# State matmuls in four quadrants, the first four block rows mirrored by column, and a new order of work, in a graph layer with a Mamba-2 block

**Profiler page.** The page is one execution under the profiler, slowest core; times in us unless marked ns, Lnnn a source line. Parts: engine busy times, 40 slices in busy tenths (PEclk is TensorE's granted clock), DMA queues, the critical chain, the costliest instruction groups (busy, mean ns, idle before and its releaser), DMA issues.

```text
span 192.8 us, 3405 instructions; the slowest of 8 cores (188.5 to 192.8 us)
## 1 busy us (share of the span) xinstructions
PE 158.7 (82%) x1000; PEld 99.7 (52%) x1000; DVE 135.1 (70%) x431; ACT 121.5 (63%) x313; POOL 80.4 (42%) x116
## 2 busy tenths in 40 slices
PE   0000097979999999999999999996999999999984
PEld 0000053544654665445453666563767767578874
DVE  0521857166858898342983699899999899968881
ACT  2140435374965998124598859997978897884830
POOL 7800413202333357222012144518394677369831
PEclk9999999999999999999999999999999999999995
DMA  4999999999999630000003000300003010031011
GB/s 92 307 164 315 336 307 288 307 329 315 342 269 352 228 113 3 2 0 0 0 0 82 3 0 2 85 2 0 3 0 78 7 54 2 10 79 54 3 54 54
DMA packets 11473, 22.38 MB, mean 116 GB/s; under 512 B 1216, under 2 KB 4416, under 8 KB 11456
## 3 DMA queue, kind: packets, MB, share of 16 engines
q1 hardware_dynamic: 11456, 22.17, 38.6%
HBM read 19.55 MB, written 1.05 MB: 107 GB/s over the span
## 4 chain that ended last, share of the span: by engine, by line
PE 33%; DVE 21%; DMA 15%; ACT 14%; issue 7%; POOL 4%; SPq 3%; DVEq 0%; ACTq 0%; POOLq 0%
DMA work<-in_adj_t 15%; PE bank L1335 14%; DVE graph L949 5%; PE bank L1326 4%; ACT graph L603 2%; ACT xn L544 2%; PE bank L1502 2%; ACT graph L522 2%; POOL rs L380 2%; PE bank L1405 2%; PE bank L1462 2%; PE bank L1472 2%; DVE graph L990 2%; DVE state L980 1%; SPq L304 1%
## 5 line engine op out<-in xcount | busy, mean ns | idle before, releaser
L1335 PE MATMUL bank<-graph,xd 128*128 128x512 f32 x128 | 63.0, 608 | 16.7 <-DVE xd L827 16.7
L515 ACT ACTIVATE graph<-graph 128x512 f32<-128x512 f32 (+7 forms) x26 | 19.8, 761 | 31.3 <-DVE graph L800 31.3
L1335 PEld LDWEIGHTS bank<-graph,xd 128*128 128x128 f32 x128 | 21.9, 195 | 32.9 <-DVE xd L827 19.7
L800 DVE TENSOR_TENSOR graph<-graph,work 128x512 f32<-128x512 f32 (+7 forms) x26 | 22.7, 875 | 22.1 <-DMA work<-in_adj_t 22.0
L363 POOL TENSOR_TENSOR rsd<-deg,half 128x1 f32<-128x1 f32 x16 | 10.0, 628 | 48.3 <-DVE deg L813 48.3
L949 DVE SCALAR_TENSOR_TENSOR graph<-graph,w_late 128x512 f32<-128x512 f32 x36 | 28.2, 809 | 0.1
L1326 PEld LDWEIGHTS bank<-ident,graph 128*128 128x128 f32 x120 | 14.6, 142 | 22.6 <-issue 9.1
L1326 PE MATMUL bank<-ident,graph 128*128 128x128 f32 x120 | 17.8, 278 | 10.0 <-ACT graph L515 10.0
L1405 PE MATMUL bank<-xnT,w_late 128*128 128x512 f32 x40 | 21.3, 617 | 0.0
L522 ACT ACTIVATE graph<-bank 128x512 f32<-128x512 f32 (+3 forms) x36 | 18.5, 518 | 2.5 <-PE bank L1326 2.2
L603 ACT ACTIVATE graph<-bank,ncum 128x128 f32<-128x128 f32 x64 | 18.3, 378 | 1.9 <-PE bank L1428 1.8
(11 more groups left out here) (116 smaller groups left out, 319.6 us busy)
## 6 DMA issues: line engine op xcount, KB each, us to landing
graph<-in_adj SPq DMA_DIRECT2D x5, 448.0 KB, 12.3
work<-in_adj_t SPq DMA_DIRECT2D x5, 448.0 KB, 13.6
graph<-in_adj SPq DMA_DIRECT2D x5, 384.0 KB, 13.8
work<-in_adj_t SPq DMA_DIRECT2D x5, 384.0 KB, 14.5
graph<-in_adj SPq DMA_DIRECT2D x5, 320.0 KB, 11.2
work<-in_adj_t SPq DMA_DIRECT2D x5, 320.0 KB, 13.5
graph<-in_adj SPq DMA_DIRECT2D x6, 256.0 KB, 6.1
work<-in_adj_t SPq DMA_DIRECT2D x6, 256.0 KB, 6.6
```

The source lines that it names most:

```text
L515: a_.activation(cols, cols, ACT.Relu, accum_out=rsp[:, j, slot:slot + 1]).then_inc(relu_done, 1)
L800: v_.tensor_tensor(cols, cols, at[n % RING][:, 0:(b - a) * P], ALU.add).then_inc(added, 1)
L1335: ins = t_.matmul(p_lap[q][:, :], xd[:, k, :], S_[:, k, q * LT:(q + 1) * LT], start=(k == 0), stop=(k == KT - 1))
```

**Starting point.**

| | us |
|---|---|
| Median of 3 runs | 194.34 (193.56 to 194.69) |
| The profiled execution's own time | 194.49 |
| Its span, slowest of 8 cores | 192.8 (cores 188.5 to 192.8) |
| PE busy | 158.7 (82%) |
| VectorE busy | 135.1 (70%) |
| ScalarE busy | 121.5 (63%) |
| GpSimd busy | 80.4 (42%) |
| Chain that ended last | PE 33%, VectorE 21%, DMA 15%, ScalarE 14% |

**Reference program.**

```python
# x: (8, 2048, 128), adj: (2048, 2048)
An = relu((adj + adj.T) * 0.5)
d = sum(An, axis=1) ** -0.5
x = x + relu((I - d[:, None] * An * d[None, :]) @ (layernorm(x) @ W))
zxbcdt = layernorm(x) @ W_in                      # z 256, x|B|C 384, dt 4
xBC = silu(conv_b + depthwise_conv(xBC, 4 taps))  # causal, along the tokens
dt = softplus(dt + dt_bias); dA = dt * -exp(A_log)
# 16 chunks of 128 tokens, 4 heads of 64, state 64:
#   Y = (C B' * exp(segsum(dA))) @ (x dt) + exp(cumsum dA) * (C @ state) + D x
#   state = exp(sum dA) * state + B' @ (decay * x dt)
Y = Y * silu(z); Y = Y * rsqrt(mean(Y * Y) + eps) * norm_w
x = x + Y @ W_out @ W_lin + b_lin
```

**Change tried.** Four things change together.

1. The state matmuls of `chunk_out` cross over for j = 1: heads 2 and 3 are kept on the other half of the partitions, so that the four 64x64 matmuls use all four combinations of row half and column half. The output of j = 1 goes to the bank that held the chunk's operands, and `chunk_in` waits for the `skip` of two chunks before.
2. The mirrored blocks that come from block rows 0 to 3 and go to rows 4 to 15 are grouped by their source: the four blocks of one source row and four rows of destination to an eviction, which takes no row sum; VectorE adds up their rows (`column_sums`). The other blocks from row 4 on go by groups of four as before, but for a whole group at once.
3. x is laid out so that each of its four loads reads one contiguous stretch.
4. The order of calls on VectorE, ScalarE, GpSimd and PE is new.

```diff
+EAGER = 4
+ORDER = []
 for _j in range(KT - 1):
+    _four = _j // 4 * 4
+    if _j < EAGER:
+        if _j + 1 < EAGER:
+            ORDER.append((_j + 1, _j + 2, 0, _j + 1))
+        ORDER += [(_k, _k + 4, _j, _j + 1) for _k in range(EAGER, KT, 4)]
+    elif _j % 4 == 3:
+        ORDER += [(_k, _k + 1, _four, _four + 4) for _k in range(_j + 1, KT)]
+    else:
+        ORDER.append((_j + 1, _j + 2, _four, _j + 1))
...
-                    sp.dma_start(x1[:, part, :], x[:, part, :]).then_inc(x_in[i], 16)
+                    own = slice(j * P * F, X_CUT[i + 1] * P * F)
+                    sp.dma_start(x1[:, part, :], x[own].rearrange("(p c f) -> p c f", p=P, f=F)).then_inc(x_in[i], 16)
...
+                if k1 - k > 1:
+                    a_.activation(S_[:, k:k1, i0 * P:i1 * P], p_mir[m % 4][:, :].rearrange("p (k n) -> p k n", n=P),
+                                  ACT.Copy).then_inc(mir_done, 1)
...
+            def column_sums(n):
+
+                k0, k1, i0, i1 = ORDER[COLUMNS[n]]
+                dve.wait_ge(mir_done, COLUMNS[n] + 1)
+                v_.tensor_reduce(out=rsp[:, k0:k1, i0], in_=S_[:, k0:k1, i0 * P:i1 * P], axis=mybir.AxisListType.X,
+                                 op=ALU.add).then_inc(columns_summed, 1)
...
             def skip(h, c):
...
-                    ins = v_.scalar_tensor_tensor(xc, xc, dcol[:, j:j + 1], p_y[:, j * P:(j + 1) * P],
-                                                  ALU.mult, ALU.add)
+                    ins = v_.scalar_tensor_tensor(xc, xc, dcol[:, j:j + 1], y_of(n, j)[:, 0:P], ALU.mult, ALU.add)
...
             def chunk_in(h, c):
...
-                wait(pe, m_done, n - 1)
-                wait(pe, xdt_done, n - 1)
+                wait(pe, yst_done, n - 1)
...
             def chunk_out(h, c):
...
-                        half_y = p_y[hh * HD:(hh + 1) * HD, j * P:(j + 1) * P]
-                        t_.matmul(half_y, xdtb[:, cb, 2 * j + hh, :], Mx[:, cb, 2 * j + hh, :], start=(j == 0), stop=False,
-                                  skip_group_check=True)
+                        t_.matmul(y_of(n, j)[hh * HD:(hh + 1) * HD, 0:P], xdtb[:, cb, 2 * j + hh, :], Mx[:, cb, 2 * j + hh, :],
+                                  start=True, stop=False, skip_group_check=True)
...
-                              xdd[:, cb, hh, :, :].rearrange("p j d -> p (j d)"), start=False, stop=True, skip_group_check=True)
+                              xdd[:, cb, hh:H - hh:3 - 2 * hh, :], start=False, stop=True, skip_group_check=True)
...
-                        rows = slice(hh * HD, (hh + 1) * HD)
-                        ins = t_.matmul(p_y[rows, j * P:(j + 1) * P], state[rows, cb, j, :], CE[rows, cb, j, :],
+                        kept = (hh + j) % 2
+                        rows = slice(kept * HD, (kept + 1) * HD)
+                        ins = t_.matmul(y_of(n, j)[hh * HD:(hh + 1) * HD, 0:P], state[rows, cb, j, :], CE[rows, cb, j, :],
                                         start=False, stop=True, skip_group_check=True)
```

More of the change, by code:

```diff
@@ L6 @@
 from concourse import mybir
+from itertools import product as product_of
 from contextlib import ExitStack
@@ L105, in mirrors_for, with columns_for @@
+assert sorted((k, i) for k0, k1, i0, i1 in ORDER for k in range(k0, k1) for i in range(i0, i1)) == \
+    [(k, i) for k in range(KT) for i in range(k)]
+COLUMNS = [m for m, (k0, k1, i0, i1) in enumerate(ORDER) if k1 - k0 > 1]
 def mirrors_for(k):
-    return max([n + 1 for n, m in enumerate(ORDER) if m[0] == k], default=0)
+    return max([n + 1 for n, m in enumerate(ORDER) if m[0] <= k < m[1]], default=0)
+def columns_for(k):
+    return max([n + 1 for n, m in enumerate(COLUMNS) if ORDER[m][0] <= k < ORDER[m][1]], default=0)
@@ L110, in piece_with, with piece_slot, mirror_slot @@
 def piece_with(j, i):
     return next(n for n, (row, a, b) in enumerate(PIECES) if row == j and a <= i < b)
+def piece_slot(n):
+    return EAGER + n - pieces_to(PIECES[n][0])
+def mirror_slot(m):
+    k, _, i0, _ = ORDER[m]
+    return EAGER + pieces_to(k + 1) - pieces_to(k) + (max(i0 - EAGER, 0) // 4)
 def sum_slots(j):
-    return pieces_to(j + 1) - pieces_to(j) + (j + 3) // 4
-SLOTS = max(sum_slots(j) for j in range(KT))
+    first = 0 if j >= EAGER else EAGER
+    rows = sum(k0 == j and k1 == j + 1 for k0, k1, _, _ in ORDER)
+    return slice(first, EAGER + pieces_to(j + 1) - pieces_to(j) + rows)
@@ L123, in group_of @@
+SLOTS = max(sum_slots(j).stop for j in range(KT))
 def group_of(t):
@@ L805, in degree @@
                 wait(dve, mir_done, mirrors_for(j))
+                wait(dve, columns_summed, columns_for(j))
                 row, safe, var, neg = (deg[:, i, j:j + 1] for i in range(4))
-                v_.tensor_reduce(out=row, in_=rsp[:, j, 0:sum_slots(j)], axis=mybir.AxisListType.X,
+                v_.tensor_reduce(out=row, in_=rsp[:, j, sum_slots(j)], axis=mybir.AxisListType.X,
                                  op=ALU.add).then_inc(rowsum_done, 1)
@@ L1019, in _ @@
             add(0)
-            stats(0)
             add(1)
             add(2)
+            stats(0)
             add(3)
+            degree(0)
+            stats(1)
             add(4)
-            degree(0)
+            column_sums(0)
+            stats(2)
+            normed_x(0)
+            add(5)
+            column_sums(1)
+            stats(3)
             diagonal(0)
-            add(5)
-            stats(1)
-            stats(2)
             degree(1)
-            normed_x(0)
+            normed_x(1)
+            column_sums(2)
+            column_sums(3)
             diagonal(1)
-            normed_x(1)
             add(6)
             add(7)
+            column_sums(4)
             degree(2)
-            stats(3)
             add(8)
+            out_weights()
+            add(9)
             normed_x(2)
-            out_weights()
             diagonal(2)
-            add(9)
+            add(10)
             degree(3)
-            add(10)
+            normed_x(3)
             diagonal(3)
-            normed_x(3)
+            column_sums(5)
+            stats(4)
+            stats(5)
+            column_sums(6)
+            column_sums(7)
+            column_sums(8)
             add(11)
-            stats(4)
+            stats(6)
+            column_sums(9)
             degree(4)
+            normed_x(4)
             add(12)
             diagonal(4)
-            normed_x(4)
             add(13)
-            stats(5)
+            add(14)
             degree(5)
-            stats(6)
-            add(14)
+            stats(7)
             diagonal(5)
+            stats(8)
             add(15)
             normed_x(5)
-            stats(7)
             add(16)
             degree(6)
-            diagonal(6)
-            normed_x(6)
             add(17)
             degree(7)
+            column_sums(10)
+            normed_x(6)
+            diagonal(6)
+            add(18)
             diagonal(7)
-            stats(8)
             normed_x(7)
-            add(18)
             stats(9)
@@ L1154, in _ @@
             link(1, 7)
-            operands(0, 0)
             link(1, 8)
             link(1, 9)
-            decayed_g(0, 0)
             link(1, 10)
@@ L1161, in _ @@
             cum_part(1, 0)
-            operands(0, 1)
             cum_part(1, 1)
+            operands(0, 0)
             cum_part(1, 2)
             cum_part(1, 3)
+            decayed_g(0, 0)
+            decayed_g(0, 1)
             conv_tap(1, 0, 1)
+            gnn(2)
+            operands(0, 1)
+            next_state(0, 0)
             skip(0, 0)
-            next_state(0, 0)
-            decayed_g(0, 1)
-            gnn(2)
             residual(2)
             stats2(2)
+            aggr2(2)
+            skip(0, 1)
+            next_state(0, 1)
             conv_tap(1, 0, 0)
-            aggr2(2)
+            operands(0, 2)
+            shift2(2)
             conv_tap(1, 1, 2)
-            conv_tap(1, 2, 2)
-            next_state(0, 1)
-            shift2(2)
-            operands(0, 2)
-            conv_tap(1, 1, 1)
             decayed_g(0, 2)
             operands(0, 3)
+            conv_tap(1, 2, 2)
+            conv_tap(1, 1, 1)
             conv_tap(1, 2, 1)
-            skip(0, 1)
+            conv_tap(1, 1, 0)
+            decayed_g(0, 3)
+            steps_in(2)
             conv_tap(1, 2, 0)
-            conv_tap(1, 1, 0)
-            steps_in(2)
-            decayed_g(0, 3)
-            skip(0, 2)
             link(2, 0)
             next_state(0, 2)
+            skip(0, 2)
             link(2, 1)
@@ L1200, in _ @@
             link(2, 9)
+            link(2, 10)
+            conv_tap(2, 0, 2)
+            cum_part(2, 0)
+            cum_part(2, 1)
             skip(0, 3)
[L1202 to L1203 removed]
+            cum_part(2, 2)
+            cum_part(2, 3)
             operands(1, 0)
             next_state(0, 3)
[L1206 to L1210 removed]
             operands(1, 1)
+            decayed_g(1, 0)
             decayed_g(1, 1)
[L1213 removed]
             gnn(3)
```

(150 more changed lines are left out.)

435 lines of the change are left out of this document (201 added, 234 removed).

**Outcome.** Slower: a run takes 0.94% more time than it did.

The changed kernel took 195.78 us, the median of 9 runs (195.03 to 196.61); the kernel before took 193.84 us, run beside it as often (192.16 to 194.79). The ratio is 1.0094, with a 95% interval of 1.0057 to 1.0131. The forecast was 190.6 us and faster; the time lies above its range.

What follows compares the result with a forecast made beforehand. The prediction took ScalarE's evictions to bound the stream's end, and nearly full PE and VectorE the second part. From 194.3 us it took 2.0 for the stream and 1.7 for quadrants: 190.6 us, between 186.5 and 194.8 us.

Steps and rivals of the forecast that it cites:

- The end of the stream comes 2 us earlier: Adjacency stream: evictions fill PE's early holes and ScalarE sheds 2.4 us of accumulator reads, so the stream ends 2 us earlier.
- Quadrants save 4.6 us of PE, 1.7 us of the time: Second part: state matmuls on four quadrants save 0.29 us x 16 = 4.6 us of PE; VectorE hides all but 1.7 us.
- The wait of chunk_in on skip is absorbed, or lengthens every chunk: Second part: new order absorbs chunk_in's wait, perhaps nothing gained or lost; otherwise 0.2 us longer in most of 16 chunks.
- The sum: Whole kernel: 194.3 - 2.0 (stream) - 1.7 (quadrants) = 190.6 us.
- The strongest way to the other side: Column sums delay VectorE's adds and loads, chunk_in's skip wait adds 0.2 us in most chunks: 196.5 us; slower, chance 0.12.

**Why the prediction was wrong.**

- **The cause of the loss, which the prediction did not have, is TensorE's clock.** The change lets PE finish the early work sooner; near 42 us it runs dry and waits 2.6 to 3.6 us for block row 4, whose add and degree stand in VectorE's queue behind the new column sums. From about the end of the pause the granted clock is 0.50 for some microseconds on six of eight cores, and that costs each 1.4 to 3 us of a stretch in which PE is the bound. With three otherwise useless 128x512 matmuls put into the pause, and nothing else changed, no core fell there and the kernel went from 195.78 us (1.0094 of the kernel before, run beside it) to 192.39 us (0.9959 of it).
- **"The end of the stream comes 2 us earlier": this step failed.** PE's early idle time shrank as forecast (busy for all of 30 to 40 us, and for 7.25 instead of 5.92 us of the ten before), ScalarE was relieved, and VectorE's twelve sums took 0.68 us each, near the 0.6 us assumed. But four of those sums stood ahead of the second add of row 4, and the stream ended at 77.5 us on average, as it had. The forecast moved PE's work into the early holes and did not ask what PE would have left to do afterwards, with row 4 not yet ready. With the three matmuls in the pause the end came at 76.2 us, against 77.5 us in the profile of before and 77.0 us in the run with the old stream and the new Mamba part. Those two hold the same stream and differ by 0.5 us, so without the clock the term was right in sign, and worth some 0.8 to 1.3 us and not 2.
- **"Quadrants save 4.6 us of PE, 1.7 us of the time": the first was too large, the second did not show.** PE saved 3.3 us over 16 chunks (10.5 to 7.2 us on a core with the full clock there), as the eight records of a chunk went from 0.66 to 0.45 us rather than to half. On the same core PE's idle time in the Mamba part grew from 7.7 to 10.2 us, with its waits for VectorE's skip and next_state up from 0.6 to 3.7 us; one product more than before, 0.86 us, is left in that part; and it took 112.5 us on both sides. So nothing came of the 1.7 us. With the quadrants alone undone in the changed kernel that part took 113.7 us, 1.2 us more, so under the new order they are worth something; of these 1.2 us against before, the product more is 0.86 us, and what the rest is was not taken apart. With the old stream and the new Mamba part, where as many products are left as before, PE was busy for 3.0 us less on that core and idle for 3.1 us more.
- **"The wait of chunk_in on skip is absorbed, or lengthens every chunk": neither is the story.** It takes 2.6 us of PE in sum, most of what the quadrants freed. With the old stream and the new Mamba part, seven of eight cores took 112.6 to 113.1 us for that part, against 112.4 to 113.5 us before; no core lost 0.2 us a chunk.
- **The sum was made for one core, and the time is that of the slowest of eight.** The changed kernel's cores with a clock above 0.979 took 189.7 us, as the cores of before did (189.6 us); the others took 192.7 us. In each of eight runs the slowest was one of these. One short fall near 45 us takes back about what the stream had gained (four such cores end at 189.3 to 190.5 us). A second fall, near 140 us, adds 1.8 us on two cores of eight in the profiled run; these two had the longer first fall as well and, at 193.6 and 194.4 us, set its time. The new Mamba part alone, with the stream as before, took 1.0074 of before and the new stream alone 1.0069, so either half had a loss.
- **The strongest way to the other side**, column sums that hold back the adds on VectorE, named a real queue: ScalarE waited 3.85 us for such an add. But the transfers hardly starved (DMA share 0.99 from 42 to 45 us, and 0.91 in the six us behind), and what made it dear was the clock. Moving one add ahead of the sums left the time at 1.0086 of before; bringing all of row 4 ahead of sums not needed yet gave 1.0055, with the pause one step later. The time named for that case, 196.5 us, was near the outcome for another reason.

What stays open is which feature of the new Mamba part lets the clock fall near 140 or 165 us. It falls there with the stream as before (on one core of eight), and without the quadrants (on one of eight), so it needs neither the new stream nor the quadrants. PE is idler there than before (busy for 3.83 instead of 4.79 us of the 5 us from 155 us on, on the core that fell near 164 us), with no single wait above about 1 us ahead of any of these falls. Filling these small waits was not tried, and with the pause at 42 us filled, the two slowest cores of the profile, at 190.5 us, are one with this fall and one whose stream ended late. The contiguous x was not tested alone: its 448 KB load landed in 8.5 instead of 11.6 us in the profiles, and what that gave the stream is not known. Nor were the three matmuls tried in the kernel before, which has no such pause.

**What to carry to other kernels.**

When a change moves PE's work into earlier holes, follow it to the point where PE has used up what the other engines have made ready: a pause between two full stretches can cost more than its length through the clock, and here three unread matmuls of 2.7 us in all, put into the pause, made the changed kernel 1.3% faster. Read the clock of every core and not of one: a low mean clock struck 27 of 64 cores here, and the slowest core in each of eight runs. Time that is saved on one of two engines that are both nearly full can turn into waits for the other, as the 3.3 us of the state matmuls did.

**What was not expected of the hardware.**

- The length of the pause did not tell which cores fell: core 7 waited 3.62 us and kept the clock, core 3 waited 2.82 us and lost it. The falls come in two sizes, 1.4 to 1.7 us and 3 us of lost time.
- The clock also fell with no long pause: at 140 us on core 6, where PE had been busy for 1.26 of 2 us and for 3.87 of the 4 us before that, with no single wait above 0.8 us.
- Four 64x64 matmuls in f32 on four quadrants (eight records) took 0.45 us, against 0.66 us on two quadrants. The Trainium skill's page "TensorEngine Tiling (Array Packing)" counts four independent tiles of 64x64 in "Tiling Modes"; this trace agrees that they overlap more than two do, and the gain is 0.2 us of 0.66 us here.
